# A two-chain scan convolution: readings for the statistics planned per step, normalising split within a step, and chain 0's first chunks normalised in natural order

**Trace summary.** The page is one execution under the profiler, slowest core; times in us unless marked ns, Lnnn a source line. Parts: engine busy times, 40 slices in busy tenths (PEclk is TensorE's granted clock), DMA queues, the critical chain, the costliest instruction groups (busy, mean ns, idle before and its releaser), DMA issues.

```text
span 2218.8 us, 31771 instructions
## 1 busy us (share of the span) xinstructions
PE 2046.3 (92%) x10066; PEld 1713.2 (77%) x10066; DVE 1944.5 (88%) x3864; ACT 1653.2 (75%) x3080; POOL 560.7 (25%) x341
## 2 busy tenths in 40 slices
PE   2887889999998999999998999999999999998887
PEld 0776777887886788888787778888887887887877
DVE  7887879999997999999897899989989999988997
ACT  6888887678888888568888888758888655644543
POOL 0222222222222222222222222222222222222222
PEclk7998999999999999999999999999999999999999
DMA  9575544445565656236555655425654423423221
GB/s 381 165 226 189 193 140 167 131 133 178 175 201 167 206 171 224 102 112 200 178 178 175 214 178 187 147 89 162 198 180 161 156 89 112 134 67 112 90 90 67
DMA packets 218565, 356.53 MB, mean 161 GB/s; under 512 B 5280, under 2 KB 201888, under 8 KB 218400
## 3 DMA queue, kind: packets, MB, share of 16 engines
q1 hardware_dynamic: 218400, 354.51, 49.1%
HBM read 236.52 MB, written 117.96 MB: 160 GB/s over the span
## 4 chain that ended last, share of the span: by engine, by line
PE 56%; DVE 24%; ACT 10%; issue 9%; DVEq 0%; DMA 0%; POOLq 0%; POOL 0%; ACTq 0%
PE y_ps L375 34%; PE minus_ps L375 11%; PE one_ps L375 10%; DVE z L714 6%; ACT xn L481 6%; DVE e L724 3%; DVE z L726 2%; ACT positive L509 2%; DVE ends L744 2%; DVE part L686 2%; DVE y_ps L700 1%; DVE e L737 1%; DVE part L685 1%; DVE y_ps L690 1%; DVE y_ps L692 1%
## 5 line engine op out<-in xcount | busy, mean ns | idle before, releaser
L365 POOL TENSOR_TENSOR xr<-positive,xr 128x800 f32<-128x800 f32 (+1 forms) x334 | 559.2, 1674 | 1652.0 <-DVE middle L730 1287.6
L375 PE MATMUL y_ps<-ends,w 128*128 128x264 f32 (+1 forms) x4008 | 804.2, 355 | 28.7 <-DVE ends L744 28.7
L375 PEld LDWEIGHTS y_ps<-ends,w 128*128 128x128 f32 x4008 | 669.8, 188 | 144.9 <-issue 44.9
L481 ACT ACTIVATE xn<-xr,norm 128x102 f32<-128x102 f32 x1528 | 767.3, 587 | 1.4 <-DVE norm L673 1.4
L375 PE MATMUL y_ps<-e,w 128*128 128x272 f32 (+1 forms) x2004 | 466.5, 369 | 72.5 <-ACT positive L506 47.7
L375 PE MATMUL minus_ps<-middle,w 128*128 128x272 f32 (+1 forms) x2004 | 458.9, 365 | 20.6 <-DVE part L686 17.4
L375 PE MATMUL one_ps<-middle,w 128*128 128x272 f32 (+1 forms) x2004 | 464.1, 368 | 0.0
L375 PEld LDWEIGHTS y_ps<-e,w 128*128 128x128 f32 x2004 | 348.2, 192 | 149.1 <-issue 56.4
L714 DVE SCALAR_TENSOR_TENSOR z<-y_ps,xn 128x864 f32<-128x864 f32 (+1 forms) x326 | 303.0, 930 | 136.8 <-PE y_ps L375 75.3
L375 PEld LDWEIGHTS minus_ps<-middle,w 128*128 128x128 f32 x2004 | 348.9, 191 | 87.2 <-DVE part L686 28.4
L506 ACT ACTIVATE positive<-y_ps 128x272 f32<-128x272 f32 (+1 forms) x334 | 163.1, 488 | 321.1 <-DVE z L714 297.2
(11 more groups left out here) (66 smaller groups left out, 694.3 us busy)
## 6 DMA issues: line engine op xcount, KB each, us to landing
xr<-in_x SPq DMA_DIRECT2D x96, 1200.0 KB, 8.9
out<-xr SPq DMA_DIRECT2D x96, 1200.0 KB, 6.3
stat_in<-in_x SPq DMA_DIRECT2D x124, 900.0 KB, 5.1
xr<-in_x SPq DMA_DIRECT2D x4, 900.0 KB, 10.9
xr<-in_taps SPq DMA_DIRECT2D x1, 576.0 KB, 13.5
bias_col<-in_bias SPq DMA_DIRECT2D x1, 0.5 KB, 14.7
```

The source lines that it names most:

```text
L365: nc.gpsimd.tensor_tensor(x_row(c, n, lo, hi), positive[lane][:, lo:hi, :], x_row(c, n, lo, hi), ALU.add).then_inc(row_final[lane], 1)
L375: return nc.tensor.matmul(bank, weight, moving, start=start, stop=stop, skip_group_check=True)
L481: last = nc.scalar.activation(rows_n, rows, ACT.Identity, scale=norm[c][:, g % 2, 0, b:b + 1], bias=norm[c][:, g % 2, 1, b:b + 1])
```

**Timings so far.**

- time, median of 3 runs: 2223.5 us (2222.58 to 2224.07)
- the profiled execution: its own time, its span: 2220.57 us, 2218.8 us
- busy: PE, DVE, ACT, POOL: 2046.3 (92%), 1944.5 (88%), 1653.2 (75%), 560.7 (25%)
- chain that ended last, by engine: PE 56%, DVE 24%, ACT 10%, issue 9%
- L529 and L538, a sum and a square sum over 1800 elements: x118 each, mean 1796 and 1787 ns
- L481, normalising (two instructions for an image and chunk): x1528, mean 587 ns
- L506 and L509, the two ReLU writes: x334 each, mean 488 and 803 ns
- L714, DVE, the next row's input: x326, mean 930 ns; 136.8 us idle before it

**Task.**

```python
def reference(x, kernel, bias):            # x (64, 128, 36, 100) f32, kernel (128, 9, 1, 128)
    xn = group_norm(x, groups=32, eps=1e-5)         # mean, var over 4 channels x 36 x 100, per image
    carry = 0
    for row in range(36):                           # a scan down the rows
        carry = relu(conv1d(xn[:, :, row, :] + carry, kernel, padding=4) + bias)   # 9 taps along W
        out[:, :, row, :] = carry
    return x + out
```

**Patch.** The readings are listed per step ahead of time: two instructions (one half) in a step, three in steps 23 to 28, never two halves; chain 0's come in steps 16 to 28, 49 to 64 and 85 to 100, chain 1's in 0 to 15, 33 to 48, 69 to 84 and 105 to 120. Chain 0's chunks 0 to 7 (rows 0 to 23) are normalised into natural order, one instruction over 3 x 100 elements an image, and DVE reads them with a stride of three elements; from chunk 8 on they are planes again, and POOL clears the pads of the two buffers in between. Within a step ACT's normalising is split into a part ahead of lane 0's ReLU and a part behind it. DVE takes the order that the stage with both chains had (outputs of lane 0, differences, end streams, outputs of lane 1) in the alone stages too; there it had formed the differences and end streams ahead of the outputs.

```diff
@@ -35,7 +35,6 @@
     CHUNKS = H // R
     ALL_CHUNKS = GROUPS * CHUNKS
     XS, NS = 3, 2
-    NORM_AT = ((0, 3), (3, 6), (6, 8))
@@ -46,13 +45,12 @@
     BN = 2 * PIECES * 6
-    TAKES = range(13, 13 + 2 * G)
     AGGREGATE, MEANS, VARIANCES, SCALES = 29, 30, 31, 32
     LANES = (0, 1)
-    LEAD = H - TAKES[0]
+    LEAD = 23
     STEPS = ROWS + LEAD
     MIDDLE = G // 2
     HALVES = ((0, MIDDLE), (MIDDLE, G))
@@ -84,9 +82,36 @@
         g, r = divmod(step - LEAD * c, H)
         return (g, r) if g + 1 < GROUPS else None
-    def taken_in(c, step):
-        at = before_next_group(c, step)
-        return (at[0] + 1, at[1] - TAKES[0]) if at and at[1] in TAKES else None
+    readings = {step: [] for step in range(STEPS)}
+    def read_from(c, g, first, late=STEPS):
+        step = first
+        for j in range(2 * G):
+            for squares in (False, True):
+                if len(readings[step]) == (3 if step >= late else 2):
+                    step += 1
+                readings[step].append((c, g, j, squares))
+    read_from(1, 0, 0)
+    read_from(0, 1, 2 * G, late=LEAD)
+    for g in range(2, GROUPS):
+        read_from(0, g, H * (g - 1) + AGGREGATE - 2 * G)
+    for g in range(1, GROUPS):
+        read_from(1, g, H * (g - 1) + AGGREGATE + 4)
+    def natural(c, k):
+        return c == 0 and R * k <= LEAD
+    def norm_parts(c, k):
+        if c or R * k <= LEAD:
+            return ((0, 3), (3, 6), (6, 8))
+        return ((0, 3), (3, 5), (5, 8))
     x_view = x.rearrange("b c h w -> c b (h w)")
     out_view = out.rearrange("b c h w -> c b (h w)")
@@ -109,7 +134,7 @@
             return [make(f"{name}{lane}") for lane in LANES]
         xr = per_chain(lambda n: sb(n, [C, XS, G, R * W]), "xr")
-        xn = per_chain(lambda n: sb(n, [C, NS, R, M, S]), "xn")
+        xn = per_chain(lambda n: sb(n, [C, NS, R, M * S]), "xn")
         positive = per_lane(lambda n: sb(n, [C, G, W]), "positive")
         z = per_lane(lambda n: sb(n, [C, 7 * PLANE]), "z")
@@ -159,6 +184,7 @@
         mask_cleared = sem("mask_cleared")
         mask_ready = sem("mask_ready")
         pads_cleared = sem("pads_cleared")
+        pads_moved = sem("pads_moved")
         weights_step = sem("weights_step")
         planes_written = sem("planes_written")
         one_done = per_lane(sem, "one_done")
@@ -197,9 +223,14 @@
             k, r = divmod(n, R)
             return xr[c][:, k % XS, lo:hi, r * W:(r + 1) * W]
+        def xn_planes(c, k):
+            return xn[c][:, k % NS, :, :].rearrange("p r (m n) -> p r m n", m=M)
         def xn_row(c, n, lo, hi):
             k, r = divmod(n, R)
-            return xn[c][:, k % NS, r, :, K * lo:K * hi]
+            if natural(c, k):
+                return xn[c][:, k % NS, r, M * K * lo:M * K * hi].rearrange("p (n m) -> p m n", m=M)
+            return xn_planes(c, k)[:, r, :, K * lo:K * hi]
@@ -220,12 +251,16 @@
             return a.rearrange("p (g k) -> p g k", k=K)
-        def image_planes(c, k, b):
+        def image_rows(c, k, b):
             rows = xr[c][:, k % XS, b, :].rearrange("p (r w) -> p r w", w=W)
+            if natural(c, k):
+                return ((rows, xn[c][:, k % NS, :, M * K * b:M * K * b + W]),)
             at = K * b
-            return ((rows[:, :, 0:W:M], xn[c][:, k % NS, :, 0, at:at + U]),
+            return ((rows[:, :, 0:W:M], xn_planes(c, k)[:, :, 0, at:at + U]),
                     (rows[:, :, 1:W].rearrange("p r (k m) -> p r m k", m=M)[:, :, 0:2, :],
-                     xn[c][:, k % NS, :, 1:M, at:at + U - 1]))
+                     xn_planes(c, k)[:, :, 1:M, at:at + U - 1]))
+        FIRST_IN_PLANES = min(k for k in range(ALL_CHUNKS) if not natural(0, k))
@@ -319,10 +354,10 @@
             for slot in range(SLOTS, FIRST_SLOTS):
                 sp.wait_ge(stat_taken[slot], uses[slot])
             for step in range(STEPS):
+                for c, g, j, squares in readings[step]:
+                    if squares and j + 2 < 2 * G:
+                        load_half(c, g, j + 2)
                 for c in CHAINS:
-                    taken = taken_in(c, step)
-                    if taken and taken[1] + 2 < 2 * G:
-                        load_half(c, taken[0], taken[1] + 2)
                     at = before_next_group(c, step)
                     if at and at[1] == AGGREGATE and at[0] + 2 < GROUPS:
                         for j in range(2):
@@ -365,9 +400,21 @@
                 nc.gpsimd.tensor_tensor(x_row(c, n, lo, hi), positive[lane][:, lo:hi, :], x_row(c, n, lo, hi),
                                         ALU.add).then_inc(row_final[lane], 1)
+            def move_pads(k):
+                for lane in LANES:
+                    pool.wait_ge(q_ready[lane], R * (k - NS + 1))
+                pads = xn_planes(0, k).rearrange("p r m (g k) -> p r m g k", k=K)
+                nc.gpsimd.memset(pads[:, :, 0, :, U:K], 0.0).then_inc(pads_moved, 1)
+                for j in range(1, M):
+                    nc.gpsimd.memset(pads[:, :, j, :, U - 1:K], 0.0).then_inc(pads_moved, 1)
             for step in range(STEPS):
                 for lane in LANES:
                     final(lane, step)
+                for k in range(FIRST_IN_PLANES, FIRST_IN_PLANES + NS):
+                    if step == R * (k - NS + 1) - 2:
+                        move_pads(k)
         @block.tensor
         def _(pe):
@@ -476,8 +523,10 @@
                     if k >= NS:
                         for lane in LANES:
                             act.wait_ge(q_ready[lane], step_of(c, R * (k - NS + 1) - 1) + 1)
+                        if natural(c, k - NS) and not natural(c, k):
+                            act.wait_ge(pads_moved, M * (k - FIRST_IN_PLANES + 1))
                 for b in range(first, end):
-                    for rows, rows_n in image_planes(c, k, b):
+                    for rows, rows_n in image_rows(c, k, b):
                         last = nc.scalar.activation(rows_n, rows, ACT.Identity,
                                                     scale=norm[c][:, g % 2, 0, b:b + 1],
                                                     bias=norm[c][:, g % 2, 1, b:b + 1])
@@ -544,10 +593,25 @@
                 act.wait_ge(var_eps[c], g + 1)
                 nc.scalar.activation(stat[c][:, 3, :], stat[c][:, 2, :], ACT.Sqrt).then_inc(root_ready[c], 1)
-            def normalise_next(c, step):
-                k, part = divmod(step - LEAD * c, R)
-                if -1 <= k < ALL_CHUNKS - 1:
-                    normalise(c, k + 1, *NORM_AT[part])
+            def read(c, g, j, squares):
+                if squares:
+                    take_square_sum(c, g, j)
+                else:
+                    take_sum(c, g, j)
+            def normalised_in(c, step):
+                k, at = divmod(step - LEAD * c, R)
+                if not -1 <= k < ALL_CHUNKS - 1:
+                    return None
+                first, end = norm_parts(c, k + 1)[at]
+                if step >= ROWS or c == 0 and (step >= LEAD or at == R - 1):
+                    split = end
+                elif c == 0 or at == R - 1 and step >= LEAD:
+                    split = end - 1
+                else:
+                    split = first
+                return k + 1, first, split, end
             act.wait_ge(warmed, 1)
             nc.scalar.activation(warm[:, 0:1], warm[:, 0:1], ACT.Sqrt)
@@ -564,30 +628,26 @@
             act.wait_ge(weights_loaded, 32)
             for step in range(STEPS):
-                halves = [(c,) + taken_in(c, step) for c in CHAINS if taken_in(c, step)]
-                alone = step < LEAD or step >= ROWS
                 take_one(0, step)
                 for c in CHAINS:
                     at = before_next_group(c, step)
                     if at and at[1] == SCALES:
                         roots(c, at[0] + 1)
-                if halves:
-                    take_sum(*halves[0])
+                for reading in readings[step][:1]:
+                    read(*reading)
                 take_one(1, step)
-                if halves:
-                    take_square_sum(*halves[0])
-                early = [c for c in CHAINS if not alone and c == 0
-                         or (step + 1 - LEAD * c) % R == 0 and step + 1 < STEPS and work(0, step + 1)[0] == c]
-                for c in early:
-                    normalise_next(c, step)
+                for reading in readings[step][1:2]:
+                    read(*reading)
+                parts = [(c, normalised_in(c, step)) for c in CHAINS if normalised_in(c, step)]
+                for c, (k, first, split, end) in parts:
+                    if first < split:
+                        normalise(c, k, first, split)
                 positive_part(0, step)
-                for half in halves[1:]:
-                    take_sum(*half)
-                    take_square_sum(*half)
-                for c in CHAINS:
-                    if c not in early:
-                        normalise_next(c, step)
```

(35 more changed lines are left out.)

**Outcome.** The kernel now needs 4.3% less time.

| | before | after |
|---|---|---|
| time, median | 2223.0 us (2221.58 to 2224.07) | 2127.4 us (2127.27 to 2127.86) |
| ratio, 95% interval | | 0.9571 (0.9554 to 0.9587) |

The account below looks back on a forecast made before the run. Bounds: DVE 91% busy in alone stages, ACT in the first stage, PE 98% busy with both chains. 26 + 18 + 17 - 6 = 55 us less gave 2168.5, shaded to 2172 us, range 2145 to 2200.

Parts of the forecast that it names:

- The collision of DVE with POOL: Alone stages: end stream meeting POOL's 1.19 us add takes 1.29 us; 0.4 us off each of 46 steps, 18 us less.
- The strongest way to the other side: Alone stages: DVE idle for products and ACT's copy, 1.4 us more for 46 steps, 64 us; 2250 us; slower 0.05.
- The doubled halves: Both chains: two stretches lack matmul records worth 9 and 12 us; about 17 of these 21 come back.
- Steps 23 to 28: Both chains: these steps take half a half more each, which fills ACT; 6 us more.
- The first stage: Chain 0 alone: natural order saves about 1.3 us a step, steps 13 to 15 lose their second half; 26 us less.
- The shading: Whole kernel: the sum of 2168.5 us was raised to 2172 us, since the three gains partly overlap.

**Why the prediction was wrong in size.**

The direction was right, and so were three mechanisms: natural order lightens ACT in the first stage, DVE's new order takes an end stream out of POOL's add, and the planned readings end the doubled halves. The forecast was 55 us of gain, shaded to 51.5, and 95.6 us were measured. The main cause of the result is that waits and drawn-out instructions went in four places, and not only where ACT's load or the number of halves fell. Undone one at a time in the changed kernel, the parts cost: DVE's order in the alone stages 37.1 us, the placing of the normalising 30.4, the planned readings 17.5, the natural order 8.1.

Together that is 93.1 of the 95.6 us, but the nearness is in part chance. By the traces the last stage is in the sum nearly twice (20.5 us for the order and 11.6 for the placing, where 19.4 were gained), since there the placing is worth nothing without the order, and the order less than half without the placing. The first stage is in it with 33.6 of 37.2 us, and the doubled halves with 18.8 of 24.4.

**The step that failed most: no term for where the normalising stands.** The forecast priced the normalising only as load on ACT (natural order halves it for chain 0's first chunks). The change also moved it within a step: in most steps of the alone stages, and with both chains for the last share of chain 1's chunk, in one step of three. Putting the old placing back cost 30.4 us; by the trace 13.7 of them lie in the steps with both chains, for which the forecast had no gain but that of the doubled halves, and 11.6 in the last stage. Before, every third step with both chains took 14.39 us and the others 13.6 and 13.77. In the timeline of before, in such a step (DVE and ACT; start, us):

```profile
1905.53 1.06 DVE L714 SCALAR_TENSOR_TENSOR z<-y_ps,xn 128x864 f32<-128x864 f32 x1 [0.71 <-PE y_ps L375]
...
1907.01 0.91 ACT L509 ACTIVATE positive<-y_ps 128x528 f32<-128x528 f32 x1
1907.74 2.04 ACT L481 ACTIVATE xn<-xr,norm 128x102 f32<-128x102 f32 x4
...
1909.81 1.06 DVE L714 SCALAR_TENSOR_TENSOR z<-y_ps,xn 128x864 f32<-128x864 f32 x1 [0.97 <-ACT xn L481]
```

and in the kernel after:

```profile
1795.66 1.06 DVE L774 SCALAR_TENSOR_TENSOR z<-y_ps,xn 128x864 f32<-128x864 f32 x1 [0.73 <-PE y_ps L422]
...
1797.14 0.90 ACT L558 ACTIVATE positive<-y_ps 128x528 f32<-128x528 f32 x1
1797.87 1.06 ACT L530 ACTIVATE xn<-xr,norm 128x102 f32<-128x102 f32 x2
1798.97 1.06 DVE L774 SCALAR_TENSOR_TENSOR z<-y_ps,xn 128x864 f32<-128x864 f32 x1
```

Lane 1's next input needs the last two images of chain 1's chunk, which ACT made only after lane 0's ReLU; DVE waited 0.97 us. With one of the two done ahead of the ReLU, DVE follows at once, and the step takes 13.6 us. Where ACT takes no readings, from step 121 on, the placing is worth 7.4 us. Where ACT also takes a half, the time moves instead of going: the pattern of three steps was 13.60, 14.39, 13.77 and is 13.57, 13.59, 14.57. Another step now has six images and a half, and there DVE waits 1.63 us for a normalised image (step 41 of the kernel after). In the last stage the same placing decides whether lane 1's ReLU is late for PE: with the old placing alone put back, that stage took 8.48 us a step in place of 7.95. The wait was to be read in the trace of before: 56.6 us of DVE's idle time ahead of the next row's input ended with a normalised chunk. It was no measure of the gain, though: 43.3 us of such idle time are left in the kernel after.

**The collision of DVE with POOL: right in kind, sized at half.** The forecast saw that the 1.19 us add of POOL met the first end stream (1.29 us in place of about 0.45), but took only 0.4 us a step, 18 us for the 46 alone steps, fearing that DVE would then wait for TensorE's products. Undone, the order cost 37.1 us; in the last stage the forecast came to 9 us, where 19.4 were gained. DVE did not wait much: a step of the last stage fell from 8.84 to 7.95 us, and all end streams there now take 0.45 us. Two runs show that the collision, and hardly the order in itself, is what pays: with the add merely released later, the kernel before gained 17.9 us; and in the changed kernel with the old order the same release gave back 35.4 of the 37.1 us. The last stage needs two things, though: with the collision gone but the old normalising it took 8.29 us a step, and with the new normalising but the collision 8.89 us. While the collision stands, moving ACT's work gains nothing (8.84 and 8.89 us): DVE, drawn out by the add, sets the step.

**The strongest way to the other side did not come.** It held that DVE, its differences behind the outputs, would stand idle for the products and for ACT's copy by 1.4 us a step, 64 us in all, which gave 2250 us. In the first stage of the changed kernel DVE was idle 3.9 us ahead of the 45 additions that take the copy. With the old placing of the normalising put back it does come, in part: then such additions of the last stage waited up to 1.14 us for the copy, 14.7 us in 13 of 19 steps, and in the changed kernel 0.3 us. The new placing is what keeps the copy on time there. The additions of the first stage of the changed kernel, and one of the last stage with the old placing:

```profile
L745 DVE TENSOR_TENSOR part<-plus_one,minus_ps 128x136 f32<-128x136 f32 x45 | 12.9, 287 | 3.9 <-ACT plus_one L542 3.9
```
```profile
1990.13 0.30 DVE L741 TENSOR_TENSOR part<-plus_one,minus_ps 128x136 f32<-128x136 f32 x1 [1.14 <-ACT plus_one L540]
```

**The doubled halves: 17 us forecast, 24.4 measured.** The two stretches of three steps in which ACT took two halves a step took 107.8 us and take 83.4. The forecast counted missing matmuls in 150 us windows (21 us) and then took a fifth off without giving a reason. With only the old plan put back they cost 18.8 us, so some 5 us of the 24.4 hang on the other parts; in that run the second half stood behind the normalising and not ahead of it, and how much is due to that was not tried. Steps 23 to 28, with 1.5 halves each, cost 5.8 us against 6 forecast, and with one half each again they gave 6.2 back; ACT is busy 78.6 of 85 us there.

**The first stage: 26 us and half of the order's 18, together 35, forecast; 37.2 measured**, but not for the reason given. Natural order was to carry most of it, by halving ACT's load for these chunks, and was worth 8.1 us. Before, DVE waited 13.8 us for the next normalised chunk in that stage, in seven of its steps; in the changed kernel it waits 5.7 us, and with planes put back 13.0. DVE's order was worth 14.6 us there, and the planned readings 7.0 in steps 13 to 15.

**The shading** of 3.5 us for overlapping gains had no ground that the runs bore out. In the last stage two parts helped each other: the new placing was worth nothing without the new order (8.89 us a step), the order alone 0.36 us (8.48), both 0.89 (7.95).

**What to carry to other kernels.**

When one engine works back to back, look at which of its instructions are longer than their twins of the same shape: 1.29 beside 0.45 us was a collision, and moving the other engine's release was worth nearly as much as reordering eight instructions (35.4 of 37.1 us). For every piece of filler work ask not only how long it is, but which instruction of its own engine stands right behind it and who waits for that one: doing more of the normalising in the wait ahead of the first ReLU, and less between the two, with the shares that go with it, was worth 30.4 us without less work. Where a row shows an instruction that waited in one step of three, count those steps, put the wait into the sum, and ask which other step it may move to. And where parts are undone one at a time, add up their costs by stage: parts that need each other are counted twice.

**What the runs showed of the hardware.**

Groups of the first stage of the kernel after (mean ns behind the comma), then of before:

```profile
L774 DVE SCALAR_TENSOR_TENSOR z<-y_ps,xn 128x432 f32<-128x432 f32 x46 | 33.9, 738 | 10.5 <-ACT xn L530 5.7 <-PE y_ps L422 4.8
...
L530 ACT ACTIVATE xn<-xr,norm 128x300 f32<-128x300 f32 x56 | 33.0, 627 | 0.0
...
L530 ACT ACTIVATE xn<-xr,norm 128x198 f32<-128x198 f32 x24 | 15.7, 656 | 0.0
...
L530 ACT ACTIVATE xn<-xr,norm 128x102 f32<-128x102 f32 x24 | 12.4, 515 | 0.0
```
```profile
L714 DVE SCALAR_TENSOR_TENSOR z<-y_ps,xn 128x432 f32<-128x432 f32 x44 | 26.6, 606 | 15.4 <-ACT xn L481 13.8 <-PE y_ps L375 0.3
```

- 300 elements in natural order take ACT 627 ns, less than 198 elements written as planes (656 ns). The Trainium skill, "ScalarE: Activation LUTs", section "What ACT_TABLE_LOAD costs", gives 186 ns, 93 ns for each pointer operand and 0.833 ns an element; with two such operands that is an estimate of 622 ns for 300 elements, and the trace agrees. By the same page of the Trainium skill the plane pieces would by estimate take about 457 and 537 ns; the trace has 515 and 656, so the measurement decides, and the strided patterns cost more.
- DVE paid for it: reading the natural order with a stride of three elements took 738 ns (mean of 46) where planes took 606 ns, for 432 elements from PSUM and SBUF; with planes put back in the changed kernel it took 606 ns again.
- DVE's additions with one operand in PSUM ran at their usual 0.28 to 0.30 us under POOL's add (0.30 and 0.29 us at 1963.11 and 1963.32 us of the kernel after), while instructions with both inputs in SBUF were held: 1.29 us for 0.45, 0.60 for 0.29. The add, which has both inputs in SBUF, took 1.19 us where it ran free in 1.04. The Trainium skill, "SBUF — State Buffer", section "Who interferes with whom", says that a DVE instruction with two SBUF inputs contends with a GpSimd instruction that reads SBUF and one with at most one SBUF input does not; the trace agrees.
